# Graph layer on one core: packed block numbers, a gather stage without loops, and node statistics inside the sort

## The edit

The table of the tiles' blocks is no longer two tables of offsets. Six block numbers of five bits are packed to a word; TensorE and VectorE load 24 words at a time, three times in the stage, and take a tile's number out of its word by a shift, a mask and a multiplication on registers. The gather stage is written out for all 416 tiles on every engine. In the sort, chunk 0 has no node block, chunk 12 has two (11 and 12), and the node statistics, the biases and the packing move to VectorE's steps of chunks 0 and 1. Three matrices of constants are made with fewer selections on GpSimd, and the edge keys are made earlier.

```diff
-        off_p = sb("off_p", [1, NT], I32)
-        off_s = sb("off_s", [1, NT], I32)
+        word_f = sb("word_f", [1, 2 * WORDS])
+        word_i = sb("word_i", [1, 2 * WORDS], I32)
+        blk_words = sb("blk_words", [1, WORDS], I32)
+        packing = sb("packing", [1, WORDS * PACK])
...
+        def nodes_of(kc):
+            return [b for b in range(NB) if kc == (b + 1 if b < NB // 2 else b)]
+
+        def steps_of(kc):
+            nodes = nodes_of(kc)
+            if len(nodes) == 2:
+                return [(nodes[0], 0, 1, 2, 3), (nodes[1], 4, 5, 6, 7)]
+            where = (2, 3, 5, 6) if kc == 1 else (0, 1, 4, 5) if kc + 1 < NCH else (0, 1, 2, 3)
+            return [(b, *where) for b in nodes]
...
# GpSimd: constants
-            for d in range(1 - J, J):
-                select(same_bin[:, :], same_bin[:, :], ALU.not_equal, 1.0, -BW * d, line, -1)
-            for d in range(1, J):
-                select(before_stream[:, :], before_stream[:, :], ALU.not_equal, 1.0, -BW * d, line, -1)
+            pool.wait_ge(bins_cast, 1)
+            pool.affine_select(out=before_stream.rearrange(blocks, j=J), in_=same_bin.rearrange(blocks, j=J),
+                               compare_op=ALU.is_gt, fill=0.0, base=0, pattern=[[BW, J], [0, BW]],
+                               channel_multiplier=-1).then_inc(consts_ready, 1)
...
# VectorE: before the sort
-            V.tensor_scalar(off_p[:, :], bank[4][0:1, 0:NT], -1.0, float(2 * H), ALU.add, ALU.mult)
-            V.tensor_scalar(off_s[:, :], bank[4][0:1, 0:NT], -1.0, float(SW), ALU.add, ALU.mult).then_inc(tabs_ready, 1)
...
-            dve.wait_ge(x_loaded, 16)
-            for b in range(NB):
-                last = V.bn_stats(stats[:, b, :], xs_b[:, b, 0:H])
-            link(last)
-            for b in range(NB):
-                last = V.bn_aggr(mv[:, b, :], stats[:, b:b + 1, :])
-            last.then_inc(var_ready, 1)
...
# VectorE: inside the sort
+                    if kc == 0:
+                        if c == 0:
+                            biases()
+                        if 1 <= c <= 5:
+                            moments(range(5 * (c - 1), 5 * c))
+                        if c == 5:
+                            variances()
+                    if kc == 1 and c == 0:
+                        norms()
+                        weights()
...
+                    if kc == 1 and c == 3:
+                        tables()
...
+            def tables():
+                V.tensor_copy(ident_r[:, :], ident[:, :])
+                for i in range(3):
+                    V.memset(packing[:, :].rearrange("a (w i) -> a w i", i=3)[:, :, i], float(32 ** i)).then_inc(packing_set, 1)
+                dve.wait_ge(packing_set, 3)
+                dve.wait_ge(blk_psum, 1)
+                link(V.scalar_tensor_tensor(out=packing[:, 0:NT], in0=bank[3][0:1, 0:NT], scalar=-1.0,
+                                            in1=packing[:, 0:NT], op0=ALU.add, op1=ALU.mult))
+                link(V.tensor_reduce(word_f[:, :], packing[:, :].rearrange("a (w i) -> a w i", i=3), mybir.AxisListType.X,
+                                     ALU.add))
+                link(V.tensor_copy(word_i[:, :], word_f[:, :]))
+                halves = word_i[:, :].rearrange("a (w h) -> a h w", h=2)
+                link(V.tensor_scalar(blk_words[:, :], halves[:, 1, :], 15, None, ALU.logical_shift_left))
+                V.tensor_tensor(blk_words[:, :], blk_words[:, :], halves[:, 0, :], ALU.bitwise_or).then_inc(tabs_ready, 1)
...
# TensorE: before the sort
-            pe.wait_ge(tabs_ready, 1)
             dest(0)
-            pe.wait_ge(node_w_in, 32)
-            pe.wait_ge(bias_moved, 32)
...
+                    if kc == 1 and c == 0:
+                        pe.wait_ge(node_w_in, 32)
+                        pe.wait_ge(bias_moved, 32)
...
# TensorE: gather stage
+            def words(part):
+                _, vals = nc.values_load_multi_w_load_instructions(
+                    blk_words[0:1, part * LOADW:(part + 1) * LOADW], engines=[mybir.EngineType.PE], min_val=0, max_val=2 ** (5 * PACK) - 1,
...
+            def terms(t, word):
                 pe.wait_ge(tT_ready, t + 1)
+                off = ((word >> (5 * (t % PACK))) & 31).with_bounds(min_val=0, max_val=NB - 1) * (2 * H)
+                acc = ps_pre[t % 4][:, 0:H]
+                T.matmul(acc, tT[:, t % 4, 0:P], w1c_hi[:, :], start=True, stop=False)
+                T.matmul(acc, tT[:, t % 4, 0:P], w1c_lo[:, :], start=False, stop=False)
+                T.matmul(acc, tT[:, t % 4, P:2 * P], p_tab[:, bass.ds(off, H)], start=False, stop=False)
+                T.matmul(acc, tT[:, t % 4, P:2 * P], p_tab[:, bass.ds(off + H, H)], start=False, stop=True
                          ).then_inc(pre_psum, 1)
...
-            turn_of(0, True, False)
-            with pe.Fori(1, NT // UN - 1) as turn:
-                turn_of(turn, False, False)
-            turn_of(NT // UN - 1, False, True)
+            blks = words(0)
+            for t in range(RA):
+                transposes(t)
+                if t >= RA - TA:
+                    terms(t + TA - RA, blks[(t + TA - RA) // PACK])
+            for t in range(NT):
+                if t + RA < NT:
+                    transposes(t + RA)
+                if t + TA < NT:
+                    if (t + TA) % (LOADW * PACK) == 0:
+                        blks = words((t + TA) // (LOADW * PACK))
+                    terms(t + TA, blks[(t + TA) // PACK % LOADW])
+                node_sums(t)
...
# VectorE: gather stage
+            def add_sums(t, word):
                 dve.wait_ge(seg_psum, t + 1)
+                if t >= 1:
                     dve.wait_ge(s_added, t)
+                b = ((word >> (5 * (t % PACK))) & 31).with_bounds(min_val=0, max_val=NB - 1)
+                s = xs[:, bass.ds(b * SW, SW)]
+                V.tensor_tensor(s, s, ps_seg[t % 2][:, 0:SW], ALU.add).then_inc(s_added, 1)
...
# GpSimd: gather stage
+            for t in range(NT):
+                if t % GRP == 0:
+                    pool.wait_ge(index_made, t // GRP + 1)
+                    if t >= NG:
+                        pool.wait_ge(pre_ready, t + GRP - NG)
                 pool.indirect_dma_start(
+                    out=gath[:, t % NG, :], out_offset=None, in_=q_table,
+                    in_offset=bass.IndirectOffsetOnAxis(ap=didx[:, t % SR:t % SR + 1], axis=0),
+                ).then_inc(gathered[t % NG], 16)
```

More of the change, by code:

```diff
@@ L44 @@
 DUMP_ROWS = GR * LN
+PACK = 6
+LOADW = 24
+WORDS = 3 * LOADW
 ZR = 8
@@ L314, in load_gates @@
                              ).then_inc(gu_loaded[r], 16)
-            for g in range(SR // GRP):
-                load_group(0, g)
+            for t in range(0, SR, GRP):
+                load_group(t)
             sp.wait_ge(g_stored[0], 16 * (NB - NB // 2))
@@ L321, in _ @@
             sp.wait_ge(gh_psum, 2 * NB)
[L323 to L335, removed]
+            for t in range(SR, NT, GRP):
+                load_group(t)
+                if t < SR + 3 * GRP:
+                    r = (t - SR) // GRP
+                    load_gates(r, r)
+                    load_x(r, r)
             def serve_block(b, j):
@@ L626, in clear_sums, with moments, variances, norms @@
                     last.then_inc(sums_clear, 1)
+            def moments(bs):
+                dve.wait_ge(x_loaded, 16)
+                for b in bs:
+                    V.bn_stats(stats[:, b, :], xs_b[:, b, 0:H]).then_inc(stats_made, 1)
+            def variances():
+                dve.wait_ge(stats_made, NB)
+                for b in range(NB):
+                    last = V.bn_aggr(mv[:, b, :], stats[:, b:b + 1, :])
+                last.then_inc(var_ready, 1)
+            def norms():
+                dve.wait_ge(std_ready, 1)
+                link(V.reciprocal(rstd[:, :], rstd[:, :]))
+                V.scalar_tensor_tensor(out=nmr[:, :], in0=mv[:, :, 0], scalar=-1.0, in1=rstd[:, :],
+                                       op0=ALU.mult, op1=ALU.mult).then_inc(norm_ready, 1)
@@ L677, in _ @@
                         dest(kc + 1)
[L678 to L683, removed]
-                V.tensor_copy(didx[:, g * GRP:(g + 1) * GRP],
[L685 to L691, removed]
+                    for b, turn_at, pq_at, _, _ in steps_of(kc):
+                        if c == turn_at + 2:
+                            clear_sums(b)
+                        if c == min(pq_at + 4, len(scs) - 1):
+                            p_low(b)
@@ L700, in terms @@
                                 ).then_inc(pre_ready, 1)
-            def add_sums(turn, j, off):
-                t = turn * UN + j
+            def add_sums(t, word):
                 dve.wait_ge(seg_psum, t + 1)
-                if not (isinstance(t, int) and t < 1):
+                if t >= 1:
                     dve.wait_ge(s_added, t)
-                s = xs[:, bass.ds(off, SW)]
-                V.tensor_tensor(s, s, ps_seg[j % 2][:, 0:SW], ALU.add).then_inc(s_added, 1)
```

(121 more changed lines are left out.)

176 lines of the change are left out of this document (81 added, 95 removed).

## The program it belongs to

```python
h = maximum(layernorm(x), 0)
row, col = src, dst
edge_in = concatenate([h[row], h[col], edge_attr])          # 256 + 256 + 64
msg = relu(edge_in @ W1.T + b1) @ W2.T + b2
agg = segment_sum(msg, row, num_segments=3125)
gx = agg @ W_ih.T + b_ih
gh = h @ W_hh.T + b_hh
r = sigmoid(xr + hr); z = sigmoid(xz + hz); n = tanh(xn + r * hn)   # xr, xz, xn = split(gx); hr, hz, hn = split(gh)
return x + (1 - z) * n + z * h
```

## The kernel as it stood

| | us |
|---|---|
| device time, median of 3 runs | 1055.57 (1054.39 to 1057.17) |
| device time of the profiled execution | 1058.06 |
| its span | 1056.3 |
| TensorE busy | 904.7 |
| VectorE busy | 745.7 |
| ScalarE busy | 511.2 |
| GpSimd busy | 684.6 |
| node statistics on VectorE (25 of `bn_stats`), from 37.65 | 8.25 |

### Its profile

How to read it: one execution, slowest core, us unless ns; L and a number is a source line. 1 busy time by engine, 2 the same in 40 slices (tenths; PEclk the granted TensorE clock), 3 DMA queues, 4 the chain that set the end, 5 groups by cost and what they waited for, 6 DMA issues and landing times.

```text
span 1056.3 us, 21541 instructions
## 1 busy us (share of the span) xinstructions
PE 904.7 (86%) x5562; PEld 705.5 (67%) x5563; DVE 745.7 (71%) x2211; ACT 511.2 (48%) x1314; POOL 684.6 (65%) x730
## 2 busy tenths in 40 slices
PE   4399999999999939797797977979789797899996
PEld 3266666666666639696686966869678696786553
DVE  7756666666666518596786967769677696877998
ACT  1055555555555525464454645546455464555442
POOL 7156666665766657676766767667675776761877
PEclk9599999999999969898998989889898898989998
DMA  9456666666665568464554645556454554644783
GB/s 293 128 165 202 204 202 200 199 201 192 203 202 188 163 179 241 132 160 127 155 135 133 163 127 155 137 133 161 127 157 130 140 159 123 164 77 103 237 237 116
DMA packets 118613, 175.57 MB, mean 166 GB/s; under 512 B 15184, under 2 KB 88208, under 8 KB 118560
## 3 DMA queue, kind: packets, MB, share of 16 engines
q0 software_dynamic: 33216, 90.48, 30.2%
q1 hardware_dynamic: 80848, 79.98, 26.7%
q10 hardware_dynamic: 4496, 4.47, 1.4%
HBM read 117.62 MB, written 57.23 MB: 166 GB/s over the span
## 4 chain that ended last, share of the span: by engine, by line
PE 67%; DVE 15%; issue 8%; ACT 3%; DVEq 3%; POOL 2%; DMA 1%; SPq 0%; POOLq 0%; ACTq 0%
PE bank L1122 18%; PE bank L1037 10%; PE bank L1111 8%; PE bank L1064 6%; PE bank L1112 5%; PE bank L1114 5%; PE bank L1113 5%; DVE arena_r L592 3%; PE bank L1103 3%; PE bank L1104 3%; DVEq L711 3%; DVE arena_r L600 2%; ACT arena_r L807 2%; DVE arena L767 2%; PE bank L1065 2%
## 5 line engine op out<-in xcount | busy, mean ns | idle before, releaser
L449 POOL DMA_INDIRECT arena<-q_table,didx x416 | 394.9, 949 | 179.7 <-issue 110.4
L432 POOL DMA_INDIRECT sorted_rows<-arena,dest_i x196 | 199.5, 1018 | 137.4 <-ACT arena L814 98.1
L883 ACT ACTIVATE arena<-arena 128x256 f32<-128x256 f32 x416 | 174.2, 419 | 193.8 <-DVE arena L699 193.8
L1103 PE MATMUL bank<-ident_r,arena_r 128*128 128x128 f32 x416 | 177.3, 426 | 97.1 <-issue 85.8
L1122 PE MATMUL bank<-arena,arena_r 128*128 128x257 f32 x832 | 260.2, 395 | 0.2 <-DVE xs L708 0.2
L699 DVE TENSOR_TENSOR arena<-bank,arena 128x256 f32<-128x256 f32 x416 | 175.7, 422 | 75.9 <-PE bank L1114 74.1
L708 DVE TENSOR_TENSOR xs<-xs,bank 128x257 f32 x416 | 175.9, 423 | 50.8 <-PE bank L1122 14.6
L877 ACT ACTIVATE arena_r<-bank 128x256 fp32r<-128x256 f32 x416 | 152.5, 367 | 101.8 <-PE bank L1104 100.6
L592 DVE TENSOR_SCALAR arena_r<-lane_code,code 128x336 fp32r<-128x336 f32 x392 | 137.7, 398 | 80.3 <-PE bank L1037 80.1
L1037 PE MATMUL bank<-arena_r 128*112 128x130 f32 x1176 | 152.5, 270 | 25.6 <-DMA brow<-bias_cut 16.3
L1037 PEld LDWEIGHTS bank<-arena_r 128*112 128x112 f32 x1176 | 130.0, 179 | 47.1 <-issue 32.9
(11 more groups left out here) (183 smaller groups left out, 1191.8 us busy)
## 6 DMA issues: line engine op xcount, KB each, us to landing
arena_r<-sorted_rows SPq DMA_DIRECT2D x104, 260.0 KB, 3.0
spill<-room SPq DMA_DIRECT2D x25, 512.0 KB, 2.7
arena<-in_ea SPq DMA_DIRECT2D x24, 512.0 KB, 4.4
arena<-q_table,didx POOLq DMA_INDIRECT x416, 2.8
room<-spill SPq DMA_DIRECT2D x13, 512.0 KB, 4.0
arena<-spill SPq DMA_DIRECT2D x12, 512.0 KB, 4.0
xs<-in_x ACTq DMA_DIRECT2D x1, 3200.0 KB, 25.5
q_table<-q_tmp SPq DMA_DIRECT2D x25, 128.0 KB, 4.6
```

Of the source, the lines that this page charges most:

```text
L432: pool.indirect_dma_start(out=sorted_rows, out_offset=bass.IndirectOffsetOnAxis(ap=dest_i[:, kc, c:c + 1], axis=0), in_=rowout[0:LN, s % 8 ...
L449: pool.indirect_dma_start(out=gath[:, slot, :], out_offset=None, in_=q_table, in_offset=bass.IndirectOffsetOnAxis(ap=didx[:, j:j + 1], axi ...
L883: A.activation(m_t[:, j % 4, 0:H], pre[:, j % 4, :], ACT.Relu).then_inc(m_ready, 1)
L1103: T.transpose(bk[:, 0:P].bitcast(F32R), srt[:, g, at:at + P], ident_r[:, :])
```

## Expected

GpSimd, at 1.25 us a gather, was taken to bound the gather stage once TensorE's stops went. 1055.6 - 51 - 5 - 5 = 995 us, with a little for unpacking 998 us, range 986 to 1024.

## On the chip

The kernel now needs 4.2% less time.

The changed kernel takes 1010.23 us (median of 4 runs, 1009.55 to 1016.77), the kernel before beside it 1056.37 us (1054.39 to 1058.15): a ratio of 0.9575, with a 95% interval of 0.9557 to 0.9594. The span of the profiled execution fell from 1056.3 to 1008.0 us, by 48.3 us.

A forecast was written before the change was run, and what follows sets the result against it.

The forecast's parts named there:

- The gathers take 520 us instead of 571, 51 us less: Gather stage: TensorE's stops go and GpSimd becomes the limit, 416 gathers at 1.25 us each, 51 us less.
- each load that is left stops TensorE for about 5 us and hides behind the ring of buffers: Gather stage: the two middle loads of 24 words, about 6.8 x 24/32 = 5 us each, hide behind 16 gather buffers.
- The stage ends 5 us closer behind its last gather: End of the gather stage: no backlog of some ten tiles is left after the last gather, about 5 us less.
- The sort gains 5 us: Sort: TensorE starts about 16 us sooner, most is given back in the first and middle chunks, 5 us stays as gain.
- The new shifts, masks and multiplications cost a little, 3 us: Unpacking of block numbers: the new operations cost a little, taking the forecast from 995 to 998 us.
- The strongest way to slower, unpacking that takes a tile to 1.73 us: Gather stage: three unhidden unpacking steps of 0.21 us make the stage 720 us, kernel about 1200 us; chance of slower 0.05.

## Afterwards

### Why the prediction was right in its range and in part wrong in its reasons

**The main cause.** The gain comes from TensorE's stops at its register loads. In the kernel before, 13 loads of 32 offsets each took 7.5 us and left TensorE idle for 5.2 to 6.9 us. Without these stops GpSimd sets the pace of the gather stage, and its 416 gathers take 520.4 us instead of 569.9. With 13 loads of 32 offsets put back where they were, and no loop in the stage, the kernel took 1055.8 us, as before; with 13 loads of 32, unpacked, between the transposes and the products of a tile and each from a multiple of 32, it took 1009.8 us, as the changed kernel (1010.2 us). Such a load takes 2.1 us and stops TensorE for at most 1.8 us. So the packing adds nothing once the loads are short.

Why they are short is not shown. Two things changed together in every kernel: the loads left the place behind the node-sum product, and they begin at a multiple of eight of the table (24 and 48, or a multiple of 32) where they began at entries 3, 35, 67 and so on. The times of the loads speak for the entry: the long ones take about 0.23 us more for each value (5.7 us for 24, 7.5 us for 32), the short ones 0.06 us (1.6 and 2.1 us), VectorE's loads, all from a multiple of eight, are all short, and a short load of TensorE ran beside a node-sum product. No kernel has the one without the other.

More was left open. Three loads of packed words at the old place, instead of 13 loads of offsets, were not tried. The loads of 24 offsets there stopped TensorE for 4.4 us; TensorE gains 0.15 us on GpSimd with each tile (1.10 us against 1.25), 22 us over the 144 tiles between two loads of words, so as an estimate such stops would be made up too. Fewer loads alone may then give the same time. Nor was it tried to move the loads, or the entry at which they begin, inside the old loop. The loops cost a little: without them the stops were 6.3 us instead of 6.8, and the gathers took 564.4 us instead of 569.9. That is about what the change of the sort costs, which is why the two together leave 1055.8 us, the time before.

**The gathers take 520 us instead of 571, 51 us less: right in size.** Measured from the first gather to the last, 569.9 us became 520.4. That the stops go and GpSimd becomes the limit was right too. With every fourth gather left out the kernel took 952.6 us, and TensorE was busy without a break at 1.10 us a tile. The Trainium skill says in "DMA: Bandwidth & Descriptors", section "SWDGE vs HWDGE vs iDMA", that descriptors of GpSimd's own DMAs are computed in software on its cores; the trace agrees, with 0.95 us of GpSimd for each gather.

**The step that failed: each load that is left stops TensorE for about 5 us and hides behind the ring of buffers.** It was priced by the number of values, at 0.21 us for each. The two later loads of 24 words took 1.6 us each, 0.07 us a value, and left TensorE idle for 1.00 and 0.63 us, so there was next to nothing to hide. That the error did not touch the time is luck: GpSimd sets the pace with either price. The price holds for the loads from entry 3 behind the node-sum product (4.4 us of stop for 24 values, 6.3 us for 32). All 13 stops from which it was read were of that kind, so they could not show that other loads cost less. The Trainium skill names in "DMA: Bandwidth & Descriptors", section "Latency and other measured facts", a floor of about 600 ns for a `tensor_load`. The traces agree: the shortest load of all, eight values on VectorE, took 0.60 us.

**The stage ends 5 us closer behind its last gather: less than half as much.** From the last gather's issue to the last addition it took 13.8 us before and 11.6 us now, 2.2 us less. The backlog of tiles is gone, but the last gather's rows are added only at 909.91 us, 7.9 us after its issue at 901.97, and four additions of sums follow.

**The sort gains 5 us: wrong in sign.** It starts 15.2 us sooner, and yet the first gather came 1.9 us later. Chunks 0 and 1 took 38.4 us up to the node block of chunk 2, against 28.0 us before, though they hold one node block less. The forecast priced the statistics in chunk 0 alone, at 14 to 17 us for that chunk. It took 18.6 us, and chunk 1, counted as any other with 13 us, took 19.2. VectorE is busy for all but 0.1 of the 15 us from 35 to 50; it builds the selection matrices between pieces of the statistics, so TensorE waits, and its granted clock stays at 0.50 (1.2 GHz) until about 67 us, through most of chunk 1. Then 6.4 us go to the chunk with two node blocks. With statistics and node blocks put back where they were the kernel took 1004.9 us, so this part of the change costs 3 (profiled executions) to 5 us (medians) instead of gaining 5. Filler products that kept TensorE busy in chunk 0 brought the first gather forward by only 0.5 us (1007.5 us in all, not clear of the changed kernel), so the clock's share in this loss stays open. On the clock the Trainium skill says in "TensorE: Matmul & The Clock Gate", section "What's actually happening", that "the default state is throttled, and activity releases the throttle"; the trace agrees, with the clock at 0.50 as long as TensorE waited often and at 1.00 afterwards.

**The new shifts, masks and multiplications cost a little, 3 us: nothing was seen of them.** With the words TensorE still takes 1.10 us a tile when nothing else limits it, and 13 loads without any unpacking took the same time as the changed kernel (1009.8 and 1010.2 us).

**The node update, not in the forecast, took 1.4 us more** (94.4 us against 93.0). Ten us around the change to it had a granted clock of 0.66 (908 to 918 us), where the kernel before had 1.00 (960 to 970 us).

**The strongest way to slower, unpacking that takes a tile to 1.73 us**, fell by the same numbers.

**The sum.** Predicted were 998 us, measured 1010.2. Of the 12 us, 7 are the sort (a gain of 5 expected, a loss of 1.9 measured), 3 the end of the stage and 1.5 the gathers. The 3 us for the unpacking, of which only 1.4 us are seen, in the node update, take 1.6 back. The profiled executions differ by 3 us more (48.3 us) than the measured median does from the time that the forecast started from (1055.6 to 1010.2, 45.3 us). The parts add up to 12.5 us.

### What to carry to other kernels

An idle time in front of an instruction may belong to one long instruction on the engine's queue: look up that instruction's own time, and compare it with its like on another engine, before its amount is made smaller. Here 32 offsets took 7.5 us on TensorE and 2.1 us on VectorE. An experiment that moves a piece of work should keep all else about it, the entries that it reads too; otherwise it shows that the time can be had, and not why. Ahead of a stop that is to be removed, look for the engine that has been catching up in it; its own rate (here 416 gathers of 1.25 us) gives the new time of the stage well. Work that is moved to fill a gap on one engine has to be priced on the engine that feeds it, and together with the low clock of an engine that is kept waiting.

### What the runs showed of the hardware that was not expected

- A load of 32 values into TensorE's registers took 7.5 us or 2.1 us, one of 24 values 5.7 us or 1.6 us. The long ones stood behind the node-sum product (f32, 128x257, two passes) and began at an entry 3 above a multiple of eight; the short ones stood elsewhere and began at a multiple of eight. Which of the two counts was not shown; the time for each further value, 0.23 us against 0.06 us, and VectorE's loads speak for the entry.
- After a stop of 6.3 to 6.9 us TensorE worked at the low clock for about 5 us (a product that takes 0.35 us took 0.54). In the kernel before 32 tiles of 1.10 us and a stop of 6.8 us make 42.0 us, but the stops came every 44.4 us (616.79, 661.18): the low clock cost the other 2.4 us. The granted clock of a stretch of the gather stage (571 to 613 us) was 0.93 with such stops and 1.00 with those of at most 1.8 us.
- VectorE's loads of 32 offsets took 2.1 us each, wherever TensorE's stood. They left it idle for 1.6 to 2.0 us in the written-out stage and for up to 2.5 us in the hardware loop.
